# Scan stage of a four-layer block: where GpSimd's first scale is made, and which engine adds the second residual

**Trace summary.** The page is one execution under the profiler, slowest core; times in us unless marked ns, Lnnn a source line. Parts: engine busy times, 40 slices in busy tenths (PEclk is TensorE's granted clock), DMA queues, the critical chain, the costliest instruction groups (busy, mean ns, idle before and its releaser), DMA issues. The chain is left out here.

```text
span 1830.0 us, 23600 instructions
## 1 busy us (share of the span) xinstructions
PE 1548.6 (85%) x8234; PEld 1210.1 (66%) x8242; DVE 1275.6 (70%) x1713; ACT 877.8 (48%) x1445; POOL 832.0 (45%) x519
## 2 busy tenths in 40 slices
PE   5866768678638996997899699978999999999997
PEld 3444455445427765775677477747898988989796
DVE  6776588776759988997999699744555555555452
ACT  3444544536334434343434343335566666666563
POOL 1010011010155554754599367566515676762545
PEclk9878878888779997998899799989999999999999
DMA  7988899996872581466269426559989999999976
GB/s 208 344 261 272 280 309 363 335 307 201 293 259 90 177 309 49 154 220 235 95 206 348 161 95 229 223 214 325 367 306 246 253 262 255 260 258 224 235 183 81
DMA packets 181257, 434.16 MB, mean 237 GB/s; under 512 B 43392, under 2 KB 45440, under 8 KB 165264
## 3 DMA queue, kind: packets, MB, share of 16 engines
q1 hardware_dynamic: 106608, 269.34, 44.2%
q0 software_dynamic: 33520, 77.37, 18.4%
q10 hardware_dynamic: 41008, 85.89, 13.1%
HBM read 235.43 MB, written 205.48 MB: 241 GB/s over the span
## 5 line engine op out<-in xcount | busy, mean ns | idle before, releaser
L1550 POOL TENSOR_TENSOR mix_st<-mix_Bb,mix_du 128x2048 f32<-128x2048 f32 x64 | 291.7, 4558 | 232.2 <-DVE mix_st L2446 223.7
L2438 DVE TENSOR_TENSOR_SCAN mix_st<-mix_YY,mix_st 128x512 f32<-128x512 f32 x256 | 312.0, 1219 | 65.3 <-ACT mix_YY L2111 49.1
L2111 ACT ACTIVATE mix_YY<-mix_dt,mix_A 128x512 f32<-128x512 f32 x256 | 177.0, 691 | 321.7 <-DVE mix_st L2438 321.4
L1635 POOL DMA_INDIRECT out_x<-moe_ys,moe_meta x130 | 207.2, 1594 | 194.2 <-ACT moe_ys L2254 93.9
L1777 PE MATMUL mix_G<-mix_xThi,mix_wup 128*128 128x512 f32 x704 | 245.3, 420 | 7.6 <-issue 7.6
L2010 PE MATMUL mix_Dp<-moe_xhi,moe_whi 128*128 128x288 f32 x768 | 232.3, 302 | 1.5 <-ACT moe_xhi L2217 1.5
L2010 PE MATMUL mix_Dp<-moe_xhi,moe_wlo 128*128 128x288 f32 x768 | 226.9, 295 | 0.0
L2010 PE MATMUL mix_Dp<-moe_xlo,moe_whi 128*128 128x288 f32 x768 | 226.8, 295 | 0.0
L469 PE MATMUL front_L<-front_oh,front_pick 128*128 128x512 f32 x528 | 176.7, 472 | 45.3 <-ACT front_wst L617 28.5
L1804 PE MATMUL mix_YY<-mix_ident,mix_st 128*128 128x128 f32 x1024 | 136.4, 285 | 78.4 <-DVE mix_st L2446 78.3
L2578 DVE TENSOR_TENSOR moe_xlo<-mix_G,moe_xhi 128x512 fp32r<-128x512 f32 (+1 forms) x160 | 101.9, 638 | 130.2 <-ACT moe_xhi L2217 127.5
(11 more groups left out here) (259 smaller groups left out, 2851.1 us busy)
## 6 DMA issues: line engine op xcount, KB each, us to landing
x_by_expert<-front_zeros ACTq DMA_DIRECT2D x16, 4480.0 KB, 23.8
mix_wup<-w_halves SPq DMA_DIRECT2D x44, 1024.0 KB, 4.9
moe_raw<-in_ew SPq DMA_DIRECT2D x32, 1280.0 KB, 8.3
moe_xt<-x_by_expert SPq DMA_DIRECT2D x128, 256.0 KB, 7.9
front_idx<-in_idx SPq DMA_DIRECT2D x44, 384.0 KB, 9.3
mix_Bb<-bc_rows SPq DMA_DIRECT2D x16, 1024.0 KB, 9.7
mix_Cb<-bc_rows SPq DMA_DIRECT2D x16, 1024.0 KB, 11.3
w_halves<-front_wst SPq DMA_DIRECT2D x44, 256.0 KB, 8.2
```

Of the source, the lines that this page charges most:

```text
L1550: nc.gpsimd.tensor_tensor(st[:, g % STBUF, :, :], Bb[:, q, :, :], du[:, k % 2, :].unsqueeze(1).to_broadcast([P, NG, S]), ALU.mult).then_in ...
L1635: pool.indirect_dma_start(out=out_rows, out_offset=bass.IndirectOffsetOnAxis(ap=meta[0:rows, e % MBUF, j, 0:1].bitcast(U32), axis=0), in_= ...
L2111: nc.scalar.activation(dA, dt[:, k % 2, :], ACT.Exp, scale=A[:, c, m:m + 1]).then_inc(da_ready, 1)
L2438: nc.vector.tensor_tensor_scan(r, dA, r, 0.0, ALU.mult, ALU.add).then_inc(scanned, 1)
```

**Old kernel.**

| what | us |
| --- | --- |
| median of 3 runs (1833.36 to 1835.2) | 1834.69 |
| the profiled execution, its span | 1831.73, 1830.0 |
| busy: TensorE, VectorE, ScalarE, GpSimd | 1548.6, 1275.6, 877.8, 832.0 |
| GpSimd's input products (L1550), 64 times | 4.56 each |
| GpSimd's second residuals (L1584), 12 adds in the stage | 1.78 each |
| batch 1: VectorE's statistics of slot 0 begun (L2416), 0.38 long | 675.26 |
| batch 1: GpSimd's input product in slot 1 begun, 4.50 long | 679.39 |
| batch 1: GpSimd's four scale operations begun (L1564), last one ended | 683.85, 685.69 |
| batch 1: ScalarE's normalisation begun (L2150), after a wait of 7.11 | 685.72 |
| batch 1: GpSimd's second residual, four adds, begun and length | 753.86, 7.00 |

**Reference program.**

```python
x = x + _L0_xattn_ref(_layernorm(x, axis=-1), fside_BxS2xS2_0, ctx_1024)
x = x + _L0_ffn_ref(_layernorm(x, axis=-1), ...)           # first residual of the scan stage: x2 = x + ffn
x = x + _L1_xattn_ref(ctx_1024, _layernorm(x, axis=-1), ...)  # second residual: x2 = x2 + y * silu(z)
x = x + _L1_ffn_ref(_layernorm(x, axis=-1), ...)

# inside _L1_xattn_ref, per step of the sequence
dA = jnp.exp(d[..., None] * A)
state = state * dA + (d * u)[..., None] * b[:, None, :]
y = jnp.einsum('bdn,bn->bd', state, c)
...
y = y * silu(z)        # z = _layernorm(x)
```

**Change tried.** GpSimd makes the scale of `x` for batches 1 to 3 in slot 0, behind the input product of slot 1, rather than in slot 1 behind that of slot 2. GpSimd no longer adds the second residual; VectorE adds it in slot 7, two tiles ahead of the first product of the slot and two ahead of the second one.

```diff
@@ GpSimd
-            def second_residual(b):
-                for t in range(TT):
-                    pool.wait_ge(yz_ready, TT * b + t + 1)
-                    last = nc.gpsimd.tensor_tensor(x2[:, t, :], x2[:, t, :], y[:, (b + 1) % 2, t, :], ALU.add)
-                last.then_inc(x3_ready, 1)
...
                 if g < ALL - 1:
                     inputs_product(g + 1)
-                if l == 1 and b > 0:
+                if l == 0 and b > 0:
                     scale_and_shift(0, b)
...
-                if l == Z_SLOT + 1 and b > 0:
-                    second_residual(b - 1)
@@ VectorE
+            def second_residual(b, t):
+                dve.wait_ge(yz_ready, TT * b + t + 1)
+                last = nc.vector.tensor_tensor(x2[:, t, :], x2[:, t, :], y[:, (b + 1) % 2, t, :], ALU.add)
+                if t == TT - 1:
+                    last.then_inc(x3_ready, 1)
...
+                if l == Z_SLOT + 1 and b > 0:
+                    second_residual(b - 1, 0)
+                    second_residual(b - 1, 1)
                 products(g, 0)
                 scan(NG * g + 3)
...
+                if l == Z_SLOT + 1 and b > 0:
+                    second_residual(b - 1, 2)
+                    second_residual(b - 1, 3)
...
                 products(g, 1)
```

**Effect.** The kernel now needs 0.99% less time.

The changed kernel takes 1815.36 us (median of 4 runs, 1813.4 to 1821.13) against 1834.42 us for the kernel before: a ratio of 0.9901, 95% interval 0.9881 to 0.992, or 19 us less (15 to 22). In a second series of runs, later, it took 1818.48 us against 1833.62 us: 0.9914 (0.9895 to 0.9933), 15 us less. The forecast was 1826.4 us with a range from 1821 to 1833: the direction was right, the gain about twice what was forecast.

What follows compares the result with a forecast made beforehand. It took the loop of ScalarE's decays and VectorE's scans, sharing one decay buffer, as the bound. From 1834.7 us it took 9.3 for the earlier scale and added 1 for the adds: 1826.4 us, range 1821 to 1833.

Steps and rivals of the forecast that it cites:

- What set the time there: Scan loop: ScalarE's decays and VectorE's scans wait for each other; the late scale leaves VectorE a 6.8 us hole in slot 1.
- the scale was put at about 2 us in slot 0: Slot 0: GpSimd, idle when the statistics come, needs about 2 us, so the scale is ready when ScalarE gets there.
- Batch 1, 5.9 us forecast: Slot 1 of batch 1: nothing waits behind the hole, so the next scan starts near 681.2 instead of 687.14, saving 5.9 us.
- Batches 2 and 3, 3.1 and 0.3 us forecast: Slot 1: TensorE's logits limit batch 2's saving to about 3.1 us, its transposes batch 3's to 0.3 us.
- The adds on VectorE, a loss of 0.3 us a batch forecast: Slots 7 and 8: VectorE's adds cost 2.5 us a batch, faster products return 2.0 to 2.4; net loss about 0.3 us.

**Why the gain was about twice what was forecast.**

The forecast was 9.3 us from making the scale of `x` in slot 0, less 1 us for VectorE's four adds a batch (a slot is one group of four scans). The measured gain is 19 us in the first series of runs and 15 us in the second, of which the traces show 13.7 and 14.6 us in the scan stage. The main cause is the scale: with it alone moved, the kernel took 1820.7 us against 1832.2, and the scan stage was 13.3 us shorter, about 11 of them in the slots where the scale acts and 2.1 at the start of batch 3, which varies by 3 us between executions; with the adds alone moved it took 1832.3 us, no change in the total. The sum missed two things: what the wait for the scale did to TensorE's clock, and what GpSimd's adds held up behind them.

**What set the time there: right.** ScalarE normalises in slot 1 ahead of a decay that VectorE's next scan needs, and the scale had come behind GpSimd's 4.5 us input product. VectorE's hole of 6.8 us in batch 1 went with it, down to 0.8. One size was off without harm: the scale was put at about 2 us in slot 0 and took 3.6, as two of its four operations of 0.20 us took 1.05 and 1.09 us there, beside VectorE's products; ScalarE still waited 0.73 us for it, and the next scan began 2.0 us after the one before, as forecast.

**Batch 1, 5.9 us forecast: the first step that failed, a term put at nothing.** Slot 1 of batch 1 became 6.0 us shorter, as forecast. The step took that for all, saying that nothing waits behind the hole, and slot 2 became another 2.0 us shorter, with the scale alone too. The sum had priced the wait on VectorE and ScalarE and not what the same wait did to TensorE: it was idle for 5.8 us, and the sums, down projections and transposes behind it ran at a mean granted clock of 0.64, between the levels of 1.2 and 2.4 GHz, reaching the transposes 4.7 us after the hole where 2.6 us are enough at full clock. In slot 2 ScalarE waits for those transposes, 2.87 us before and 0.84 us after, and VectorE for ScalarE. With the scale left in its old place and 24 useless products of TensorE put into the hole, slot 1 kept its 14.7 us and slot 2 fell from 15.9 to 13.8 us: the clock and not the order of work was the reason. The trace of the kernel before had the rows for this: eight of the same sums took 1.97 us behind the hole and 1.04 us ahead of it. The Trainium skill says in "TensorE: Matmul & The Clock Gate" (What's actually happening) that the array's default state is throttled and activity releases it; these traces agree, with 0.64 behind the hole and 1.00 in the same stretch once the hole was filled.

**Batches 2 and 3, 3.1 and 0.3 us forecast: the mechanism right.** In batch 2 VectorE's next step waits for TensorE's logits, as forecast. Slots 0 and 1 lost 2.1 us in the first trace of the changed kernel, where TensorE also waited 0.69 us for a weight tile ahead of the logits, and 3.0 us in its second trace, without that wait. There slot 2 was 1.3 us longer, though, with TensorE's work ahead of it slower: after 2.96 us idle in both traces, eight sums took 1.14 us in the first and 1.97 in the second. Over slots 0 to 2 the gain was 2.0 and 1.6 us. In batch 3 ScalarE waits 6.2 us for TensorE's transposes either way, and the forecast 0.3 us did not show; the first three slots differ by up to 3 us between executions, 44.4 and 44.5 us at a mean granted clock of 0.77 and 41.5 and 42.1 us at 0.84. What sets the clock there stays open.

**The adds on VectorE, a loss of 0.3 us a batch forecast, a gain of 0.1 measured, and 2.6 us in batch 2 behind it: the second step that failed.** The trade in slots 7 and 8 was seen rightly: four adds at 1.27 us a pair against products of 2.0 us that fall back to 1.22. Slots 7 and 8 together went from 22.23 to 22.11 us in all three batches. What the forecast put at nothing is what else GpSimd's 7 us held up. In batch 2 four sends follow them in slot 8, and GpSimd was late for four slots more; its input products and small operations fell on VectorE's products, one of which took 2.64 us instead of 1.23. Slots 9 to 12 of batch 2 became 2.6 us shorter with both parts of the change, 1.9 with only the four sends moved away, 1.0 with only the adds moved, and not at all with only the scale moved. So the lateness of GpSimd was the cause, made of the adds and the sends together. How much comes back depends on collisions: in the one trace with the adds alone a small GpSimd operation took 2.13 us instead of 1.04, and GpSimd was late again, where three other traces with GpSimd on time kept the 1.04 us, begun 0.03 to 0.05 us ahead of VectorE's product in all four.

The Trainium skill says in "SBUF — State Buffer" (SBUF: two separate sides) that VectorE and GpSimd share one pair of ports: of an operation of VectorE with two SBUF inputs and one of GpSimd that reads SBUF, the one that starts first holds the pair for its whole length while the other is blocked. The traces agree: products with both inputs in SBUF went from 1.23 to 2.0 us and more beside GpSimd's arithmetic, and the one of 2.64 us, begun during an input product, ended 1.09 us after that product's end; while the scans, which read the decays from PSUM, stay at 1.22 us beside GpSimd's 4.5 us products. Where the two began within 0.05 us of each other, the order in the trace did not tell which waited: a GpSimd power begun 0.03 us ahead of a product waited once and took 2.13 us, and once did not and took 1.04.

**The range, 1821 to 1833 us: too narrow below.** The sum was 5.4 us short in the scan stage: 2.0 us for slot 2 of batch 1, 2.6 us for slots 9 to 12 of batch 2 and 1.4 us for the adds, less 1.0 us in batch 2's first slots, and small differences elsewhere. A further 5 us of the 19 measured first are not explained: the two traces outside the scan stage don't show them, the second series gave 15 us, and the runs of the changed kernel spread from 1812.9 to 1822.0 us. Whether the change saves anything behind the scan stage stays open; no trace shows it, and the profiled executions are not the fastest ones.

**What to carry to other kernels.**

A wait that one engine imposes on a chain can cost more than its length where TensorE stands idle in it: read the granted clock and the duration of TensorE's first operations behind the hole, and add what they lose if the next step waits for them. An engine off the critical path that fills its slot almost fully can't make up a delay: look several slots beyond the work that is taken off it, for the operations that its lateness lets collide. Where two parts are changed at once, run each alone: here one is worth 11 us and the other, by itself, nothing that shows in the total.

**What the runs showed of the hardware.**

The issue of an indirect send by GpSimd, mostly 0.97 to 1.0 us, took 1.36 to 2.03 us where 0.5 us or more of a product of VectorE were still to run when it began. Where the product began no more than 0.05 us ahead of the send, either could be the one that waited: the send took 2.0 us and the product 1.2, or the send 0.97 and the product 1.26 to 1.30. GpSimd's operations on 128x4 elements went from 0.20 to as much as 1.29 us beside a product: so the collision costs either side. Slots of the scan loop that hold no collision and no wait for TensorE repeat within 0.04 us between executions and chips (8.67 to 8.71 us), while the time behind the scan stage varies by 6 us, over seven traces, with the same code there; a difference of a few us is better read slot by slot than from the total.
